# Attention: rows centred by GpSimd, with negative means and an addition, instead of by VectorE

## What was changed

In attention's steps VectorE no longer centres the rows. GpSimd does, before it takes the group's root: it multiplies the sums of the two halves' means by -0.5 (negative means, 93x4), waits for this, and adds them, broadcast over 64 features, to the residual (93x256). VectorE's instruction did both at once. `AGG` is 4, `k.neghalf` holds -0.5. The centring in the other blocks' steps stays on VectorE.

```diff
+    def centre_by_gpsimd(self, pool, g, p):
+        k = self.k
+        n, g = self.owner(g)
+        if not n:
+            return
+        pool.wait_ge(n.mv, AGG * g + 1)
+        self.nc.gpsimd.tensor_tensor(k.negmean[:, p, :], k.both[:, p, :, 0], k.neghalf[:, :], ALU.mult).then_inc(n.nm, 1)
+        pool.wait_ge(n.nm, g + 1)
+
+        n.two_ago(pool, lambda m: m.xn, g, lambda h: h + 1)
+        self.nc.gpsimd.tensor_tensor(k.xc[:, p, :, :], k.H[:, group(g), :],
+                                     k.negmean[:, p, :].unsqueeze(2).broadcast_to([T, GB, D]), ALU.add).then_inc(n.xc, 1)
+
...
         def steps(i, p):
             mask_keys(i + 2, p, 1)
             mask_keys(i + 2, p, 0)
+            n.centre_by_gpsimd(pool, i + 5, 1 - p)
             n.root(pool, i + 5, 1 - p)
             n.low(pool, i + 4, p)
             spread_inverses(i + 1, 1 - p)
...
             sums(i + 1, q, 2)
             n.aggregate(dve, i + 6, p, (1,))
-            n.centre(dve, i + 5, q)
             sums(i + 1, q, 1)
             sums(i + 1, q, 0)
```

## The program it belongs to

```python
h = concatenate([patches @ W.T + b, txt], axis=1)      # (128, 93, 64)
h = h + window_attention(layernorm(h))                 # windows of 64, 8 heads of 8
h = h + top2_of_8_experts_gelu(layernorm(h))
h = h + time_weighted_attention(layernorm(h))          # RWKV time mixing
h = h + shared_and_top2_of_4_experts(layernorm(h))

def layernorm(x, eps=1e-5):
    m, v = mean(x), var(x)                             # over the 64 features
    return (x - m) / sqrt(v + eps)
```

## Where the time went without the edit

| | |
|---|---|
| time, median of 3 | 951.98 us (951.17 to 952.92) |
| the profiled execution | 952.41 us, span 950.6 us |
| busy, whole span | PE 910.6, DVE 824.4, ACT 762.6, POOL 505.7 us |
| chain that ended last | PE 56%, DVE 7%, issue 5%, POOL 2% |
| granted TensorE clock, mean | 0.989 |

### One profiled run, no edit

How to read it: one execution, slowest core, us unless ns; L and a number is a source line. 1 busy time by engine, 2 the same in 40 slices (tenths; PEclk the granted TensorE clock), 3 DMA queues, 4 the chain that set the end, 5 groups by cost and what they waited for, 6 DMA issues and landing times.

```text
span 950.6 us, 39259 instructions
## 1 busy us (share of the span) xinstructions
PE 910.6 (96%) x12180; PEld 703.1 (74%) x12180; DVE 824.4 (87%) x3295; ACT 762.6 (80%) x1944; POOL 505.7 (53%) x1009
## 2 busy tenths in 40 slices
PE   5599999999989999999999999999999899999997
PEld 3366666666659988888888888878888676666675
DVE  1798999999978888887888888879999999999995
ACT  1598999999967887888788878889999677777775
POOL 2686877888833333333333333338889455555552
PEclk9799999999989999999999999999999999999999
DMA  6800000000001222222222322220000000000000
GB/s 222 272 25 9 4 2 1 0 0 0 2 18 52 80 71 79 65 65 65 66 70 74 84 65 65 68 68 2 0 0 1 2 17 17 16 16 16 16 17 21
DMA packets 18224, 41.21 MB, mean 43 GB/s; under 512 B 5217, under 2 KB 8961, under 8 KB 17614
## 3 DMA queue, kind: packets, MB, share of 16 engines
q1 hardware_dynamic: 18152, 40.31, 14.6%
HBM read 36.34 MB, written 3.43 MB: 42 GB/s over the span
## 4 chain that ended last, share of the span: by engine, by line
PE 56%; DVE 7%; issue 5%; POOL 2%; DVEq 1%; ACT 1%; POOLq 0%; ACTq 0%
PE bank L1404 17%; PE bank L1424 17%; PE bank L1940 4%; PE bank L1919 3%; PE bank L1694 2%; PE bank L1669 2%; PE bank L1706 2%; PE bank L1439 1%; PE bank L1188 1%; PE bank L1977 1%; DVE stats L233 1%; PE bank L376 1%; PE bank L1989 1%; PE bank L1682 1%; DVE t_inv L1817 1%
## 5 line engine op out<-in xcount | busy, mean ns | idle before, releaser
L1487 ACT ACTIVATE e_hidden<-bank,consts 128x372 f32<-128x372 f32 x512 | 264.4, 568 | 69.8 <-PE bank L1404 66.7
L1424 PE MATMUL bank<-e_hidden,consts 128*64 128x186 f32 x2048 | 206.8, 321 | 0.1
L1404 PE MATMUL bank<-x_columns,w_hi 128*64 128x372 f16 x1024 | 166.7, 321 | 0.0
L1404 PE MATMUL bank<-x_columns,w_lo 128*64 128x372 f16 x1024 | 166.2, 321 | 0.0
L359 POOL TENSOR_TENSOR norm_parts<-normed,norm_parts 93x256 f16<-93x256 f32 x128 | 86.2, 673 | 141.9 <-DVE norm_parts L341 115.1
L1424 PEld LDWEIGHTS bank<-e_hidden,consts 128*64 128x64 f32 x2048 | 147.2, 136 | 14.9 <-issue 0.6
L271 POOL TENSOR_TENSOR var_eps<-variances,eps 93x4 f32<-93x4 f32 x96 | 35.2, 367 | 168.5 <-DVE variances L259 158.2
L1537 DVE SCALAR_TENSOR_TENSOR e_weighed<-bank,consts,e_weights 128x186 f32<-128x186 f32 x192 | 70.0, 406 | 39.0 <-PE bank L1424 35.2
L275 POOL TENSOR_TENSOR rstd<-var_eps,neghalf 93x4 f32<-93x4 f32 x96 | 99.4, 1035 | 7.5
L978 POOL TENSOR_TENSOR a_kmask<-a_k,consts 128x752 f32<-128x752 f32 x64 | 91.5, 1452 | 16.1 <-issue 7.4
L233 DVE BATCH_NORM_STATS2 stats<-residual 93x6 f32 (+1 forms) x512 | 78.4, 206 | 9.5 <-DMA residual<-tokens 9.4
(11 more groups left out here) (227 smaller groups left out, 2575.4 us busy)
## 6 DMA issues: line engine op xcount, KB each, us to landing
e_weights<-weights_by_expert SPq DMA_DIRECT2D x128, 186.0 KB, 3.6
pixels<-in_x SPq DMA_DIRECT2D x1, 3072.0 KB, 12.1
out<-residual SPq DMA_DIRECT2D x32, 93.0 KB
consts<-in_f SPq DMA_DIRECT2D x1, 2418.5 KB, 25.0
pixels<-in_x SPq DMA_DIRECT2D x2, 768.0 KB, 6.2
pixels<-in_x SPq DMA_DIRECT2D x1, 1536.0 KB, 11.4
residual<-in_txt SPq DMA_DIRECT2D x1, 1232.0 KB
residual<-in_txt SPq DMA_DIRECT2D x1, 1078.0 KB
```

The costliest lines, as they stand in the source:

```text
L1404: last = nc.tensor.matmul(bank[HB[c % AHEAD]][s * D:(s + 1) * D, 0:N], w[:, c * 128 + s * D:c * 128 + (s + 1) * D], xt[:, p, 0:N], start=m ...
L1424: last = nc.tensor.matmul(of_pair(YB[j % 2])[s * D:(s + 1) * D, e, :], w2[:, c, :], hid[:, c % RING, s * HALF:(s + 1) * HALF], start=c % 2 ...
L1487: nc.scalar.activation(hid[:, c % RING, :], bank[HB[c % AHEAD]][:, 0:N], ACT.Gelu, bias=b1[:, c:c + 1], scale=1.0 / WS0).then_inc(s_g, 1)
```

## A guess before measuring

GpSimd was to replace VectorE as attention's bound at about 7.31 us a group, cancelling VectorE's saving; TensorE's stops for late inverses add 1.5 to 6 us to the old time, giving 955.5 us, range 948.5 to 963.

## Measured

The kernel now needs 1.4% more time.

The changed kernel takes 965.9 us, the median of 4 runs (964.53 to 967.66); the kernel before took 952.45 us in 4 runs beside them. The ratio is 1.0143 (95% interval 1.013 to 1.0156): 13.5 us slower, outside the range of the prediction.

What follows compares the result with a forecast made beforehand.

Steps and rivals of the forecast that it cites:

- The side: Whole kernel: slower, at chance 0.62, against 0.22 for faster and 0.16 for within 0.2%.
- Both engines without slack: Steady part of attention: VectorE busy 119.75 of 120 us and TensorE 119.74, so neither has anything to spare.
- VectorE's saving of 0.33 us a group: Attention's steps: without centring, VectorE's work falls from about 7.25 to 6.92 us; 9 to 10 us if nothing else bound.
- GpSimd as the new bound, 7.31 us a step: Attention's steps: GpSimd's 6.11 us plus 0.53 and 0.67 make it the bound, cancelling VectorE's saving.
- the two new ones: GpSimd, in front of the root: negative means 0.53 us, perhaps 0.3, and adding 93x256 values 0.67 us.
- eps and root: GpSimd's work per group in attention: adding eps and taking the root were counted at 1.66 us.
- Lateness, 0.05 to 0.2 us a step: Attention: GpSimd spreads the inverses later and TensorE stops for them; 0.05 to 0.2 us per group, 1.5 to 6 in all.
- The strongest other side: Attention: negative means take 0.3 us, the addition hides its start, the period falls to 7.15 us, the kernel to about 948.

## Afterwards

### Why the prediction was wrong

The change made the kernel slower by 13.5 us (952.45 to 965.9, ratio 1.0143, interval 1.013 to 1.0156). The prediction was 955.5 us, 948.5 to 963. The side was right, the size and the main mechanism were not: it expected a slower kernel because GpSimd would become the bound and TensorE would stop for the late inverses, and neither is what cost the time. That it had the right side was luck in that sense.

**The main cause.** VectorE's instructions with two inputs in SBUF wait while GpSimd works, and the change took away the pause of GpSimd in which they ran. GpSimd no longer pauses in front of the instructions that spread the softmax inverses, where it used to wait 0.73 us for the inverses; there VectorE ran its small statistics instructions, which read two inputs from SBUF. In the changed kernel the variances (93x4 elements) take 1.27 us instead of 0.09, until GpSimd's spreading ends; VectorE's scaled rows come late; GpSimd waits 1.42 us for them; and the next step begins in the same relation. The sum closes: VectorE's step of 7.25 us, less the 0.33 us of the centring, plus 1.17 us for the longer variances is 8.09 us, and 8.04 us were measured, with VectorE recorded as busy throughout. From the variances at 121.9 us (121.8 before) to those 17 steps later it takes 136.8 us instead of 124.3; that is the loss of the profiled execution (12.2 us). Three measurements show the cause. With one more wait on GpSimd, so that it spreads only after the variances, the same kernel takes 952.4 us (951.7 for the kernel before beside it). With the three small instructions turned into reductions with a single input (which no longer compute the variance) and GpSimd running on as before, they take 0.09 to 0.15 us and the kernel 947.6, while the product behind them, with one input in SBUF and one in PSUM, takes its usual 0.53 us beside the spreading. With GpSimd's two new instructions alone, added to the old kernel with VectorE still centring, it takes 967.9 us.

The Trainium skill, "SBUF — State Buffer", section "Who interferes with whom", says that a VectorE instruction with two SBUF inputs contends with a GpSimd instruction that reads SBUF, through a read interface that both share, and that one with at most one SBUF input, outside its 2-port performance modes, does not. The trace agrees: two inputs 1.27 us, one input 0.09 us in the same place.

**Both engines without slack.** The prediction read VectorE (119.75 of 120 us busy) and TensorE (119.74) as full. By the records that holds, and it had a consequence that was not drawn. The prediction put VectorE's saving of 0.33 us a group at 9 to 10 us if nothing else bound (32 groups give 10.6), and let only GpSimd's new work cancel it. With GpSimd's addition left out (nothing is centred there any more), and VectorE's saving whole, the kernel takes 952.9 us. TensorE's weight loads then stand 7.21 us apart without a break; before they stood 7.29 apart in the mean. There were at most 0.08 us a step to win, some 2.5 us over 32 groups by this estimate.

**GpSimd as the new bound, 7.31 us a step.** The prediction added up GpSimd's instructions, 6.11 us as they stood and 1.20 for the two new ones, and made GpSimd the engine that sets the pace. This step failed: GpSimd waits 1.42 us in every step, and with VectorE let in first the same instructions fit into steps of 7.2 us. The term was too large as well. GpSimd's work in the changed kernel measures 6.63 us: masks 2.82, the two new instructions 0.95, eps and root 1.26, low half 0.63, spreading 0.97. The two new ones were 0.25 us too high, and eps and root 0.40. The addition of eps, in front of the root, was taken at its old 0.45 us; beside no centring it takes 0.20. The kernel before had the sign of this already, and the prediction read past it: the eps addition took 0.45 us where VectorE's centring, with two inputs in SBUF, started 0.01 us ahead of it, and 0.20 us at 33.53 us, where no centring ran beside it.

**Lateness, 0.05 to 0.2 us a step.** This is the step whose failure made the loss: 0.8 us a step was measured in its place (8.04 instead of 7.25). The prediction saw that GpSimd would reach the spreading after the inverses were ready and asked only what that does to TensorE. TensorE does wait, 0.71 us a step for the spread inverses, but as a consequence: where the spreading may start only behind the variances, TensorE shows no such wait and is busy 120.00 of 120 us. What GpSimd's pause was worth to VectorE, 1.2 us a step, was not asked; that term stood at nothing.

**The strongest other side.** The prediction's case for a faster kernel, a period of 7.15 us and 948 us, needed GpSimd's new instructions to be short. They are short (0.95 us), and 6.63 us of work would have allowed it; with VectorE let in between, the kernel takes 952.4 us, and TensorE's 7.21 us a step leaves no room for 7.15.

### What to carry to other kernels

When work goes to GpSimd, look at what VectorE runs in GpSimd's pauses: an instruction with two SBUF inputs that used to fall into one may now wait for a whole row of GpSimd's instructions, and a wait that gives VectorE its turn can be worth more than the work moved. A record that is many times longer than the same instruction elsewhere (1.27 against 0.09 us) can be such a wait, counted as busy. Before relieving the busiest engine, read the pace of the other one that is just as busy; here TensorE left 0.08 us a step.

### What the runs showed beside that

- The bad relation locks in. Between 100 and 115 us the changed kernel ran steps of 7.21 us with variances of 0.09 to 0.12 us; at the turn of its loop the phase shifted, and from 129 us on the variances took about 1.3 us in nearly every step up to the end of attention. One such record at 65.8 us (1.34 us) did not lock in: the steps there were 8.3 to 8.6 us long anyway, and the next variances took 0.16 us. In the good steps VectorE came to the variances at most 0.1 us before the end of GpSimd's low half; in the bad ones 0.3 to 0.4 us before it. Timelines of GpSimd and of VectorE there:

```profile
113.81 0.66 POOL L372 TENSOR_TENSOR norm_parts<-normed,norm_parts 93x256 f16<-93x256 f32 x1
114.60 0.97 POOL L1004 TENSOR_TENSOR a_rsum_spread<-a_rsum,a_one 128x192 f32<-128x192 f32 x2
```

```profile
114.45 0.10 DVE L259 SCALAR_TENSOR_TENSOR variances<-means_squares,means_apart_squared 93x4 f32<-93x4 f32 x1
...
129.44 1.34 DVE L259 SCALAR_TENSOR_TENSOR variances<-means_squares,means_apart_squared 93x4 f32<-93x4 f32 x1
```

- A waiting VectorE instruction is not always let in between two GpSimd instructions that follow closely. In the changed kernel the variances waited through the rest of the low half and both spreadings; with GpSimd's part alone three VectorE instructions each got in after one. From 60 us on it goes, in the traces, with how much of GpSimd's low half was left when the record of the variances began: with 0.26 to 0.29 us left they got in behind it (20 steps with GpSimd's part alone, one of the changed kernel), with 0.31 to 0.53 us left they waited through the spreading (18 steps of the changed kernel, two without GpSimd's addition). The two instructions behind them don't follow this: they got in with some 0.5 us of a spreading left. What decides was not tried.
- It costs both ways: GpSimd's 93x4 instruction takes 0.45 us when VectorE centres beside it and 0.20 us when it doesn't.
- The kernel before had the same waits already. In its opening the variances began while GpSimd masked keys, and the record lasts until both masks are through (35.41 + 2.85 = 38.26 us):

```profile
35.41 2.85 POOL L978 TENSOR_TENSOR a_kmask<-a_k,consts 128x752 f32<-128x752 f32 x2
```

```profile
35.88 2.40 DVE L259 SCALAR_TENSOR_TENSOR variances<-means_squares,means_apart_squared 93x4 f32<-93x4 f32 x1
38.20 0.15 DVE L247 TENSOR_TENSOR means_squares<-stats 93x8 f32<-93x8 f32 x1
```
